# Four reordered steps at the change of token pair in a state-space scan: third norm, sums, first terms, coefficients

**Trace summary.** The page is one execution under the profiler, slowest core; times in us unless marked ns, Lnnn a source line. Parts: engine busy times, 40 slices in busy tenths (PEclk is TensorE's granted clock), DMA queues, the critical chain, the costliest instruction groups (busy, mean ns, idle before and its releaser), DMA issues.

```text
span 289.5 us, 2628 instructions
## 1 busy us (share of the span) xinstructions
PE 236.6 (82%) x833; PEld 156.3 (54%) x833; DVE 234.9 (81%) x356; ACT 180.9 (62%) x234; POOL 129.0 (45%) x97
## 2 busy tenths in 40 slices
PE   0847896977999456999986738999999989999980
PEld 0846555633675124455442314646888867888860
DVE  4995899999999899967995896636449999799465
ACT  3565794569767999997886950404994365073320
POOL 2270796000005767596993832033514447435310
PEclk9987599999999755899999996999999999999997
DMA  6930000000000000000000000000000000020002
GB/s 150 403 126 1 3 0 0 0 0 0 2 0 0 0 0 1 1 0 2 0 0 1 0 0 2 2 0 2 0 0 0 2 0 1 0 75 0 0 0 72
DMA packets 3822, 6.15 MB, mean 21 GB/s; under 512 B 384, under 2 KB 2656, under 8 KB 3552
## 3 DMA queue, kind: packets, MB, share of 16 engines
q1 hardware_dynamic: 3808, 5.97, 6.1%
HBM read 4.92 MB, written 1.05 MB: 21 GB/s over the span
## 4 chain that ended last, share of the span: by engine, by line
DVE 41%; PE 35%; ACT 15%; issue 6%; DMA 2%; SPq 0%; DVEq 0%; ACTq 0%
PE ps L1157 8%; PE ps L1208 7%; PE ps L1209 7%; PE ps L1133 3%; DVE x1r L789 3%; DVE x1r_f L867 2%; PE ps L1034 2%; DVE tr L947 2%; DVE tr L789 2%; DMA bx<-in_x_dram 2%; DVE x1r L787 2%; DVE lr L787 2%; ACT bx L568 2%; DVE xr L944 2%; DVE bx L861 2%
## 5 line engine op out<-in xcount | busy, mean ns | idle before, releaser
L641 ACT ACTIVATE bs<-ps,vec 128x512 f32<-128x512 f32 x48 | 31.3, 691 | 37.9 <-PE ps L1209 35.5
L1133 PE MATMUL ps<-tr,h0sel 96*128 96x512 f32 x64 | 24.4, 510 | 15.5 <-DVE bs L867 7.3
L1133 PEld LDWEIGHTS ps<-tr,h0sel 96*128 96x128 f32 x64 | 13.2, 222 | 29.5 <-DVE bs L867 9.8
L434 POOL TENSOR_TENSOR xr<-bs,xr 128x512 fp32r<-128x512 f32 x12 | 16.1, 1345 | 24.1 <-DVE xr L944 24.1
L1208 PE MATMUL ps<-xr,wf 128*128 128x512 f32 x64 | 25.4, 396 | 0.0
L1209 PE MATMUL ps<-xr,wf 128*128 128x512 f32 x64 | 25.3, 396 | 0.0
L376 POOL CAST tr<-bs 96x512 fp32r<-96x512 f32 x4 | 2.4, 608 | 42.4 <-ACT bs L555 42.3
L434 POOL TENSOR_TENSOR tr<-bs,tr 128x512 fp32r<-128x512 f32 x8 | 10.9, 1362 | 22.5 <-DVE tr L944 22.5
L867 DVE TENSOR_TENSOR bs<-bs,ps 128x2048 f32<-128x2048 f32 x6 | 13.7, 2285 | 8.7 <-PE ps L1133 5.9
L929 DVE SCALAR_TENSOR_TENSOR bs<-ps,vec,bs 128x512 f32<-128x512 f32 x16 | 11.6, 742 | 8.8 <-ACT bs L641 8.7
L1157 PE MATMUL ps<-bs,centre 128*128 128x512 f32 x36 | 18.0, 638 | 0.0
(11 more groups left out here) (229 smaller groups left out, 724.4 us busy)
## 6 DMA issues: line engine op xcount, KB each, us to landing
bs<-in_w_mlp_dram SPq DMA_DIRECT2D x2, 1024.0 KB, 9.8
bx<-in_x_dram SPq DMA_DIRECT2D x4, 256.0 KB, 5.9
out_dram<-bdl SPq DMA_DIRECT2D x4, 256.0 KB, 2.3
bx<-in_w_mlp_dram SPq DMA_DIRECT2D x1, 768.0 KB, 7.3
bdl<-in_w_ssm_dram SPq DMA_DIRECT2D x1, 448.0 KB, 9.8
wa<-in_w_attn_dram SPq DMA_DIRECT2D x1, 256.0 KB, 2.7
w0raw<-in_w_ffn_dram SPq DMA_DIRECT2D x1, 192.0 KB, 9.1
h0T<-in_state_dram SPq DMA_DIRECT2D x1, 48.0 KB, 8.9
```

Of the source, the lines that this page charges most:

```text
L434: g.tensor_tensor(sl[:, 1, o, :], hbuf[k][:, o, :], full(sl[:, 0, o, :]), ALU.subtract).then_inc(m_lo_p, 1)
L641: a.activation(hbuf[k][:, o, :], ring(mbank(i, stage, k, o)), ACT.Gelu if stage else ACT.Silu, scale=vec[:, s + o:s + o + 1]).then_inc(m_a ...
L1133: last = m.matmul(ps[:, 2 * j + k, :], h0sel[:, n, :], tr[0:96, 0, cs(2 * (e // NG) + k)], start=True, stop=True)
```

**Old kernel.**

- median of 3 runs: 292.52 us (292.10 to 292.64)
- the profiled execution: its own time: 291.29 us
- its span, first to last instruction: 289.5 us
- busy share of PE, DVE, ACT, POOL: 82%, 81%, 62%, 45%
- scan, from the first coefficients to the last product: 103.9 to 184.9 us
- first hidden layer starts: 203.3 us
- mean granted TensorE clock: 0.922

**Reference program.**

```python
x = layernorm(x + L0_attn(x)); x = layernorm(x + L0_ffn(x))
x = layernorm(x + L1_attn(x)); x = layernorm(x + L1_ffn(x))
```

```python
# L1_attn: N = 16 states, D = 128 channels
Bm = x_trans @ W2 + b2;  Cm = x_trans @ W3 + b3;  delta = softplus(x_trans @ W1 + b1)
dB = delta[..., None] * Bm[..., None, :]
dA = exp(-celu(delta[..., None] * A))
h_new  = dA * h_prev + x_trans[..., None] * dB          # h_prev is the same for every token
output = einsum('bln,bldn->bld', Cm, h_new)
```

**Patch.** It reorders instructions and adds one semaphore; no arithmetic is added or left out.

- VectorE: x3(0) and x3(1) go from behind the products of groups 12 and 13 to behind that of group 15, with the addition of group 15's states between them. Group 11's product is made as two instructions (`state_p_half`), j = 1 first; v of group 13 stands between the halves.
- ScalarE: t of group 13 goes ahead of the two logs.
- TensorE: group 11's coefficients are made in halves, j = 1 (banks 2 and 3) ahead of the variances, j = 0 behind the wait for the logs. The first terms of chunks 0 and 1 go from behind the coefficients of group 4 to behind those of group 8, ahead of sum 6. Those of chunks 2 and 3 go from the end of the scan to behind sum 9. Sum 11 is sent with sum 10, behind the coefficients of group 13, and sums 12 and 13 move up one group each, so that only sums 14 and 15 are left at the end; the gated tiles now wait for the last product.

```diff
@@ -184,8 +184,8 @@
                              "d_ok", "d_ps")]
         c_mm, c_full, c_hi, c_lo, b_ok, bc_ok, bc_mm, w_ok, o2_ok = [
             sem(n) for n in ("c_mm", "c_full", "c_hi", "c_lo", "b_ok", "bc_ok", "bc_mm", "w_ok", "o2_ok")]
-        e_t, e_v, e_zp, e_vp, e_da, e_ch, e_p, e_add, e_add_last, e_sum = [
-            sem(n) for n in ("e_t", "e_v_dve", "e_z_pool", "e_v_pool", "e_da", "e_ch", "e_p", "e_add",
+        e_t, e_v, e_zp, e_vp, e_da, e_ch, e_half, e_p, e_add, e_add_last, e_sum = [
+            sem(n) for n in ("e_t", "e_v_dve", "e_z_pool", "e_v_pool", "e_da", "e_ch", "e_half", "e_p", "e_add",
                              "e_add_last", "e_sum")]
         y3_sq, y3_cp, y3_var, y3_ln, y3_rs, x3_ok, x3_hi = [
             sem(n) for n in ("y3_sq", "y3_copy", "y3_var", "y3_ln", "y3_rs", "x3_ok", "x3_hi")]
@@ -611,9 +611,9 @@
                     y3_square(0)
                     y3_square(1)
                 if e == NG + 3:
+                    state_t(e + 2)
                     y3_log(0)
                     y3_log(1)
-                    state_t(e + 2)
                     y3_rstd(0)
                     y3_rstd(1)
 
@@ -860,6 +860,19 @@
                         tile = vbuf[e % NB][:, j, :].rearrange("p (k n) -> p k n", n=CH)
                         v.scalar_tensor_tensor(tile, delta_ps, amax[:, n:n + 1], tile, ALU.mult,
                                                ALU.add).then_inc(e_v, 1)
+
+            def state_p_half(e, j):
+
+                dve.wait_ge(e_da, e + 1)
+                if j:
+                    dve.wait_ge(e_half, 1)
+                else:
+                    dve.wait_ge(e_ch, e + 1)
+                half = v.tensor_tensor(vbuf[e % NB][:, j, :].rearrange("p (k n) -> p k n", n=CH),
+                                       vbuf[e % NB][:, j, :].rearrange("p (k n) -> p k n", n=CH),
+                                       ps[:, 2 * j:2 * j + 2, :], ALU.mult)
+                if not j:
+                    half.then_inc(e_p, 1)
 
             def state_p(e):
                 dve.wait_ge(e_da, e + 1)
@@ -907,20 +920,23 @@
                 if e == NG - 1:
                     dve.wait_ge(d_ps, NCH)
                     state_v(NG)
-                if e + 2 < NE and e not in (NG - 2, NG + 3):
+                if e == NG + 3:
+                    state_p_half(e, 1)
+                    state_v(e + 2)
+                    state_p_half(e, 0)
+                    continue
+                if e + 2 < NE and e != NG - 2:
                     state_v(e + 2)
                 state_p(e)
-                if e == NG + 3:
-                    state_v(e + 2)
                 if e == NG + 2:
                     y3_copy(0)
                     y3_copy(1)
-                if e in (NG + 4, NG + 5):
-                    x3(e - NG - 4)
-
+
+            x3(0)
             b = vbuf[(NE - 1) % NB]
             dve.wait_ge(e_p, NE)
             v.tensor_tensor(b[:, 0, :], b[:, 0, :], b[:, 1, :], ALU.add).then_inc(e_add_last, 1)
+            x3(1)
 
 
             def mlp_tiles(i, stage, k):
@@ -1127,12 +1143,12 @@
                 pe.wait_ge(bc_ok, c + 1)
                 m.matmul(ps[:, c, :], ones_n[:, :], products[:, cs(c)], start=True, stop=True).then_inc(bc_mm, 1)
 
-            def state_ch(e):
-                for j, n in enumerate(group_states(e)):
+            def state_ch(e, sem_done=e_ch, states=range(GN)):
+                for j in states:
                     for k in range(2):
-                        last = m.matmul(ps[:, 2 * j + k, :], h0sel[:, n, :], tr[0:96, 0, cs(2 * (e // NG) + k)],
-                                        start=True, stop=True)
-                last.then_inc(e_ch, 1)
+                        last = m.matmul(ps[:, 2 * j + k, :], h0sel[:, group_states(e)[j], :],
+                                        tr[0:96, 0, cs(2 * (e // NG) + k)], start=True, stop=True)
+                last.then_inc(sem_done, 1)
 
 
             def state_first(c):
@@ -1185,23 +1201,31 @@
             state_ch(0)
             for e in range(NE - 1):
                 pe.wait_ge(e_p, e + 1)
+                if e == NG - 1:
+                    pe.wait_ge(c_lo, NCH)
                 if e == NG + 2:
+                    state_ch(e + 1, e_half, [1])
                     y3_variance(0)
                     y3_variance(1)
                     pe.wait_ge(y3_ln, 2)
-                if e == NG - 1:
-                    pe.wait_ge(c_lo, NCH)
-                state_ch(e + 1)
-                if e == 3:
-                    state_first(0)
-                    state_first(1)
+                    state_ch(e + 1, e_ch, [0])
+                else:
+                    state_ch(e + 1)
                 if e == NG - 3:
                     delta_copy(2)
                     delta_copy(3)
-                if 1 <= e <= NG:
+                if e == NG - 1:
+                    state_first(0)
+                    state_first(1)
+                if 1 <= e <= NG or e >= NG + 5:
                     state_sum(e - 1)
-                if e >= NG + 2:
+                if NG + 2 <= e <= NG + 4:
                     state_sum(e - 2)
+                if e == NG + 3:
+                    state_first(2)
+                    state_first(3)
+                if e == NG + 4:
+                    state_sum(e - 1)
 
             def product(low_weights, dst, f, wo, x, start=True, stop=True):
 
@@ -1258,14 +1282,9 @@
                 for i in range(NCH // 2):
                     for k in range(2):
                         if i == 0 and k == 0:
-                            pe.wait_ge(e_v, v_by_dve(NE - 1))
-                            gated(low_weights, i, k, range(1))
                             pe.wait_ge(e_p, NE)
-                            gated(low_weights, i, k, range(1, RING // 2))
-                            state_sum(NE - 3)
-                            state_first(2)
-                            state_first(3)
                             state_sum(NE - 2)
+                            gated(low_weights, i, k, range(RING // 2))
                             state_sum(NE - 1)
                             gated(low_weights, i, k, range(RING // 2, KH))
                         elif i == 0:
```

**Effect.** Faster: a run takes 2.8% less time than it did.

| | before | changed |
|---|---|---|
| median, first measurement | 292.58 us (292.10 to 293.43) | 284.31 us (283.82 to 284.46) |
| ratio, 95% interval | | 0.9716 [0.9687, 0.9746] |
| profiled execution, its span | 291.29, 289.5 us | 283.82, 282.1 us |

The changed kernel is 8.3 us faster; 283.8 was forecast, in a range of 281.8 to 287.2. Measured once more, with the experiments, it took 285.37 us (284.31 to 287.13) against 292.04, ratio 0.9768 [0.9733, 0.9802]. One execution is left out of its ratio: the 293.40 of the kernel with x3 alone, more than 1.5% above the fastest of that kernel.

A forecast was written before the change was run, and what follows sets the result against it. TensorE's time without work between group 10's product and the hidden layers was taken as what could be gained: 12.20 us less 3.49 gives 8.7, set against the 292.52 median for 283.8 us, range 281.8 to 287.2.

The forecast's parts named there:

- PE's work is fixed, its time without work is the gain: Group 10's product to hidden layers: 37.1 us of PE work stay, 12.20 without work fall to 3.49.
- Group 14's 8.16 us: PE at group 14: 5.52 idle, then coefficients 2.08 for 0.93 and sums 4.93 for 3.44, the last two from lower clock.
- First terms 0 and 1: 0: Moved behind coefficients 8: the 1.7 us gained at product 5 are given back by coefficients 9; net 0, 0.3 either way.
- Group 11 to sum 14: PE's timed steps after the pair change: coefficients 14 end at 173.75, 15 at 177.4, sum 14 at 182.5.
- The cast beside GpSimd: VectorE's x3 cast, held to 2.50 us, returns to 0.43; casts of tiles 2 and 3 lose 0.75 beside GpSimd.
- The clock falls at the pair change: Rival, chance 0.13: PE's 2.68 us pause ahead of 154.03 halves the clock, costing some 3.3 us; 287.1 us.
- one of the prediction's own signs of being wrong: After the pair change, a granted clock of 0.5 behind 154 would show the forecast wrong; 1.00 was expected.
- The 1.23 us: Whole kernel before: median 292.52 over profiled 291.29; gain set against the median, making 283.8 instead of 282.6.
- The sum's 8.7: Group 10's product to hidden layers: gain of 8.7 us, from PE's time without work, 12.20 before and 3.49 after.
- the restarts: PE's coefficients after a pause take 1.20 us instead of 0.93, counted as 0.28 extra per start.

The follow-up runs named there:

- x3 alone: The kernel before with only x3(0) and x3(1) moved behind the last product; 290.81 us, ratio 0.9888.
- TensorE's order alone: The kernel before with only TensorE's sums and first terms reordered as in the change; 286.36 us, ratio 0.9784.

**Why the prediction was right, and where it was not.**

- **PE's work is fixed, its time without work is the gain.** Right, and shown: putting back single parts lengthens the same stretch by no more than the pauses that this opens (0.74 and 0.66, expected 0 to 1.0 and 0.5 to 1.0). One sum in it is wrong: without the first terms PE was to idle 1.2 ahead of coefficients 13, but they are 2.64 and product 12 was to be there 2.2 early, which leaves 0.4. Measured: 0.42.
- **Group 14's 8.16 us.** Right: idle time and lower clock are gone there, also with TensorE's order alone. That the pause made the clock fall is borne out by all thirteen profiles: 0.50 at group 14 in the two with the pause of 5.5, both of the kernel before, and 1.00 in the eleven without it.
- **First terms 0 and 1: 0.** Right, shown (50.11, 50.14 and 50.14 from the scan's start to the change of pair).
- **Group 11 to sum 14.** With 0.46 added, as the changed kernel's group 10 is so much earlier (0.43 of it already at the scan's start, ahead of every change), coefficients 14 end at 175.4 (forecast 173.75), 15 at 179.1 (177.4), sum 14 at 184.2 (182.5), the last variances start at 193.4 (191.65), the hidden layers at 196.3 (194.5). The difference is 1.7 all along and was there at group 11: it is nearly all the 1.55 of the variances at the lower clock (3.27 for 1.72). Idle times were 0.73 (forecast 0.70) at group 15 and 1.00 (0.87) at the last variances.
- **The cast beside GpSimd.** Right in both places: 0.43 for x3, and 0.66 more for the casts of tiles 2 and 3 (1.41 for 0.75), where 0.75 was taken. But as a reason for the gain it was worth little: with the cast held at 2.50 again the loss was 0.74.
- **The step that failed is a chance.** "The clock falls at the pair change" was given 0.13, from one profile of the kernel before that showed 1.00. It fell in nine of eleven profiles, in both of the changed kernel, and with that one of the prediction's own signs of being wrong appeared, a clock of 0.5 behind 154. The 1.23 us between that profile (291.29) and the median (292.52) would fit such a fall: the repeated profile, with it, took 293.01. I added them to the forecast without asking where they came from. That they are the fall is not shown, as the work ahead of the change of pair differs too: its pause ended between 153.57 and 155.46 in kernels with the same code up to there.
- **The price of that fall** is not the same in the two, as far as single profiles tell. From the profile without it to the one with it, the kernel before loses 1.46 up to the hidden layers (204.84 − 203.11, less 0.27 of a later start). The changed kernel loses 2.44 more in its second profile than in its first (198.92 − 195.67, less 0.81), and 1.55 in the first: 4.0, where the rival was priced at 3.3 for 6.8 us of lower clock; here it lasted 9.4 us from PE's start at 154.38. In the kernel before, slow sums ran into time in which PE would have waited for VectorE (the idle 0.73 and 1.05 ahead of groups 12 and 13 are gone in its second profile); now little behind them waits. So without the fall the gain is 9.0 (291.29 against 283.82 − 1.55, an estimate), and with the long one 5.9 (293.01 against 287.13). The sum's 8.7 is near the former; the medians lie between, at 6.7 to 8.3. The forecast left the fall out of the changed kernel's work and put back 1.23 of unexplained time through the median, while the fall costs the changed kernel 1.55 to 4.0. That these partly met is why 283.8 came so near, and that part is luck; the pauses and the restarts were worked out.

What stays open: how much the halves of group 11 and t 13 bring over many executions, where single profiles say 0 or some 1.6, and what decides in which executions the clock falls and for how long.

**What to carry to other kernels.**

When one engine's work in a stretch is fixed, write down its time without work item by item and ask of each edit which item it removes; moving idle-time filler (here two chunks of first terms and a sum) into the pause was worth some 6 us, moving the late engine's work out of the way alone 1.7 (1.5 to 5.1 by its interval). Work put behind the last step needs cover there, or it opens a new pause. And before a clock state is read from one profile, its time is to be held against the spread of the timed runs: 291.29 was faster than all three of them, and the state that it showed did not come back in the second profile.

**What the runs showed of the hardware that was not expected.**

- One and the same pause, 2.66 to 2.68 us of idle PE, was followed by a granted clock of 1.00 in two profiles and of 0.50 in nine; a pause of 1.61 by 1.00 in one and 0.50 in another. The lower clock then stood from 154.0 to 157.4 in one execution and past 162 in others, while PE worked.
- A fall that lasted equally long (to about 163.8) cost the kernel with pauses behind it 1.46 us and the kernel without them 4.0, by one profile of each with the fall.
